# Scores and value products side by side, output projection in pairs, exponential before the values' copy

## The edit

TensorE takes the value products of a quad directly after the scores of another one, in every even step, where the key projection (or in step 0 the query projection) stood between them. In step 0 the query projection now follows both. The output projection runs as two calls of two tiles each (steps 5 and 7), both tiles side by side in one PSUM bank, in place of four calls in steps 5, 5, 6 and 7; VectorE adds two tiles behind each call. On ScalarE the copies of the value products come ahead of the keys' copy, and the exponential ahead of the values' copy.

```diff
--- before.py
+++ after.py
@@ -476,6 +476,16 @@
             dve.wait_ge(self.resid, g + 1)
         dve.tensor_tensor(self.xr[:, t, :], bank[:, 0:DIM], self.xr[:, t, :], ALU.add).then_inc(self.added, 1)
 
+    def add_pair(self, dve, bank, g, t):
+
+        g = g + self.done
+        dve.wait_ge(self.multiplied, TILES * g + t + 2)
+        if t == 0:
+            dve.wait_ge(self.resid, g + 1)
+        for i in range(2):
+            dve.tensor_tensor(self.xr[:, t + i, :], bank[:, i * DIM:(i + 1) * DIM], self.xr[:, t + i, :], ALU.add)\
+               .then_inc(self.added, 1)
+
 
 def attention(nc, loads, ln, self_ctx, ff_ctx, self_w, cross_w, ff_matrices, x1, x2, x3, ctx_dram, identity, wos, bos, early,
               late_loads):
@@ -659,18 +669,18 @@
                                 context_hi(g - GROUPS, c)
                     if front:
                         queries_in(g, s)
+                    if not late and three:
+                        output(*before(g, x, 3), 0)
+                        if x != 3:
+                            output(*before(g, x, 3), 1)
                     if s == 7 and front:
                         output(g, 0, 1)
                     if front:
                         keys_in(g, s)
-                    if not late and three:
-                        output(*before(g, x, 3), 0)
-                        if x != 3:
-                            output(*before(g, x, 3), 1)
+                    if not late and one:
+                        sm.exponential(act, *before(g, x, 1), 64 ** -0.5)
                     if front:
                         values_in(g, s)
-                    if not late and one:
-                        sm.exponential(act, *before(g, x, 1), 64 ** -0.5)
                     splitters[stage].at(m, s, lambda n: splitters[stage].round_hi(act, n))
 
             over_stages(act, body)
@@ -686,8 +696,7 @@
                         for part in range(2):
                             ln.rest_lo(dve, x_bank, g, part)
                     if s == 6 and tail:
-                        ln.add(dve, sm.y, g - 1, 1)
-                        ln.add(dve, sm.y, g - 1, 2)
+                        ln.add_pair(dve, sm.y, g - 1, 0)
                     if s == 0 and front and stage:
                         for c in range(2):
                             dve.wait_ge(c_rounded, 2 * (g - GROUPS) + c + 1)
@@ -701,8 +710,8 @@
                     if late and one:
                         sm.add_up(dve, *before(g, x, 1))
                         sm.invert(dve, *before(g, x, 1))
-                    if s in (5, 7) and tail:
-                        ln.add(dve, sm.y, g - 1, {5: 0, 7: 3}[s])
+                    if s == 7 and tail:
+                        ln.add_pair(dve, sm.y, g - 1, 2)
                     if front and s in (2, 3):
                         for t in (2 * (s - 2), 2 * (s - 2) + 1):
                             ln.statistics(dve, g + 1, t)
@@ -806,16 +815,16 @@
                                                  sm.placed[w % 2][rows, :, 8 * r + 4 * c + 2 * z + t, :], start=True, stop=True)
                 end.then_inc(sm.valued, 1)
 
-            def project_out(g, t):
-                z, t2 = divmod(t, 2)
+            def project_out(g, z):
                 pe.wait_ge(o_in, 2 * (g * QUADS + 4) + 1 + z)
-                pe.wait_ge(ln.added, TILES * (g + ln.done) + t)
-                for u in range(UNITS):
-                    w, r = divmod(u, 2)
-                    block = slice((2 * r + t2) * P, (2 * r + t2 + 1) * P)
-                    end = pe.matmul(sm.y[:, 0:DIM], outs[:, 2 * w + z, block], wo_sb[:, u, :],
-                                     start=u == 0, stop=u == UNITS - 1)
-                end.then_inc(ln.multiplied, 1)
+                pe.wait_ge(ln.added, TILES * (g + ln.done) + 2 * z)
+                for t in range(2):
+                    for u in range(UNITS):
+                        w, r = divmod(u, 2)
+                        block = slice((2 * r + t) * P, (2 * r + t + 1) * P)
+                        end = pe.matmul(sm.y[:, t * DIM:(t + 1) * DIM], outs[:, 2 * w + z, block], wo_sb[:, u, :],
+                                         start=u == 0, stop=u == UNITS - 1)
+                    end.then_inc(ln.multiplied, 1)
 
             def turn(g, part):
 
@@ -850,20 +859,16 @@
                         project_queries(g, s)
                     if s == 4 and g in (1, GROUPS + 1):
                         pe.wait_ge(loads.loaded, loaded[g // GROUPS])
-                    if s in (5, 6, 7) and tail:
-                        project_out(g - 1, {5: 0, 6: 2, 7: 3}[s])
+                    if s in (5, 7) and tail:
+                        project_out(g - 1, (s - 5) // 2)
                     if not late and one:
                         score(*before(g, x, 1))
+                    if not late and three:
+                        times_values(*before(g, x, 3))
                     if s == 0 and front:
                         project_queries(g, s)
-                    if s == 0 and tail:
-                        times_values(*before(g, x, 3))
                     if front:
                         project_keys(g, s)
-                    if s in (2, 4, 6, 8) and three:
-                        times_values(*before(g, x, 3))
-                    if s == 5 and tail:
-                        project_out(g - 1, 1)
                     if front:
                         project_values(g, s)
```

## The computation

```python
def _attention(x, ctx, wq, wk, wv, wo, bo):
    ...
    q = (x @ wq).reshape(B, N, HEADS, DHEAD).transpose(0, 2, 1, 3)
    k = (ctx @ wk).reshape(B, M, HEADS, DHEAD).transpose(0, 2, 1, 3)
    v = (ctx @ wv).reshape(B, M, HEADS, DHEAD).transpose(0, 2, 1, 3)
    sim = jnp.einsum('bhid,bhjd->bhij', q, k) * SCALE
    attn = jax.nn.softmax(sim, axis=-1)
    out = jnp.einsum('bhij,bhjd->bhid', attn, v)
    out = out.transpose(0, 2, 1, 3).reshape(B, N, INNER)
    return out @ wo + bo
n = _layer_norm(x, ln1_g, ln1_b)
x = x + _attention(n, n, a1_wq, a1_wk, a1_wv, a1_wo, a1_bo)
n = _layer_norm(x, ln2_g, ln2_b)
x = x + _attention(n, context, a2_wq, a2_wk, a2_wv, a2_wo, a2_bo)
```

## Where the time went without the edit

| what | before |
|---|---|
| time, median of 3 runs (range) | 2666.64 us (2659.68 to 2668.98) |
| the profiled execution, its time | 2663.56 us |
| its span | 2661.6 us |
| TensorE matmuls busy | 2566.5 us (96%) |
| VectorE busy | 1606.2 us (60%) |
| ScalarE busy | 1316.5 us (49%) |
| GpSimd busy | 826.6 us (31%) |
| one values' copy, L633 (ScalarE) | 603 ns |
| one exponential, L264 (ScalarE) | 1055 ns |

### Its profile

How to read it: one execution, slowest core, us unless ns; L and a number is a source line. 1 busy time by engine, 2 the same in 40 slices (tenths; PEclk the granted TensorE clock), 3 DMA queues, 4 the chain that set the end, 5 groups by cost and what they waited for, 6 DMA issues and landing times. The chain is left out here.

```text
span 2661.6 us, 89216 instructions
## 1 busy us (share of the span) xinstructions
PE 2566.5 (96%) x37888; PEld 2125.8 (80%) x37888; DVE 1606.2 (60%) x2449; ACT 1316.5 (49%) x2318; POOL 826.6 (31%) x584
## 2 busy tenths in 40 slices
PE   7989999889999999999999999999999999979999
PEld 5767777678888888888888888888888888868887
DVE  5998878576656665566656555555555555535554
ACT  5766766455545554555444444444444444422222
POOL 3434444232323232323222222222222222214443
PEclk8999999899999999999999999999999999989999
DMA  2221212233222322322233222222222222222221
GB/s 70 77 70 58 60 48 63 74 83 80 70 63 73 75 68 63 75 72 71 76 87 93 69 69 70 67 64 68 74 72 69 65 65 69 58 50 59 60 60 55
DMA packets 194350, 181.84 MB, mean 68 GB/s; under 512 B 25568, under 2 KB 153056, under 8 KB 194016
## 3 DMA queue, kind: packets, MB, share of 16 engines
q1 hardware_dynamic: 185376, 166.94, 24.1%
q10 hardware_dynamic: 8640, 9.70, 1.3%
HBM read 71.69 MB, written 20.97 MB: 35 GB/s over the span
## 5 line engine op out<-in xcount | busy, mean ns | idle before, releaser
L269 POOL TENSOR_TENSOR att_sm_e<-att_sm_e,att_sm_inverse 128x1024 f32<-128x1024 f32 x160 | 305.8, 1911 | 1343.2 <-DVE att_sm_inverse L260 1343.2
L625 ACT ACTIVATE att_keys<-att_sm_proj 128x512 f32<-128x512 f32 x320 | 191.9, 600 | 486.3 <-PE att_sm_proj L750 486.3
L816 PEld LDWEIGHTS att_sm_y<-att_wo,att_outs 128*128 128x128 f32 x2560 | 362.5, 191 | 19.6 <-issue 8.7
L816 PE MATMUL att_sm_y<-att_wo,att_outs 128*128 128x160 f32 x2560 | 371.5, 300 | 6.3 <-DVE ln_xr L477 5.6
L253 DVE TENSOR_REDUCE att_sm_total<-att_sm_e 128x16 f32<-128x1024 f32 x160 | 195.1, 1219 | 283.6 <-ACT att_sm_e L264 283.5
L633 ACT ACTIVATE att_values<-att_sm_proj 128x512 f32<-128x512 f32 x320 | 192.9, 603 | 215.4 <-PE att_sm_proj L769 214.6
L289 DVE STREAM_TRANSPOSE att_sm_e<-att_sm_e 128x1024 f32<-128x1024 f32 x160 | 198.7, 1242 | 138.0 <-POOL att_sm_e L269 131.7
L646 ACT ACTIVATE att_outs<-att_sm_out 128x512 f32<-128x512 f32 x320 | 177.3, 597 | 129.6 <-PE att_sm_out L804 80.1
L618 ACT ACTIVATE att_queries<-att_sm_proj 128x512 f32<-128x512 f32 x320 | 190.2, 594 | 95.7 <-PE att_sm_proj L730 95.7
L236 DVE TENSOR_REDUCE att_sm_top<-att_sm_scores 128x16 f32<-128x1024 f32 x160 | 191.3, 1196 | 56.6 <-PE att_sm_scores L785 56.2
L804 PEld LDWEIGHTS att_sm_out<-att_sm_placed,att_values 64*64 64x64 f32 x10240 | 166.1, 136 | 70.9 <-issue 55.2
(11 more groups left out here) (175 smaller groups left out, 5544.8 us busy)
## 6 DMA issues: line engine op xcount, KB each, us to landing
att_sm_placed<-att_sm_e SPq DMA_DIRECT2D x1280, 64.0 KB
x<-ln_xr SPq DMA_DIRECT2D x48, 320.0 KB, 2.4
ln_x<-x SPq DMA_DIRECT2D x48, 320.0 KB, 3.1
ln_xr<-x SPq DMA_DIRECT2D x48, 320.0 KB, 3.2
ip_c_x<-in_ctx SPq DMA_DIRECT2D x16, 512.0 KB, 4.8
att_c_x<-in_ctx SPq DMA_DIRECT2D x16, 512.0 KB, 4.2
ip_x<-in_x SPq DMA_DIRECT2D x16, 320.0 KB, 5.2
ln_xr<-in_x SPq DMA_DIRECT2D x16, 320.0 KB, 3.5
```

What stands on the lines that cost most here:

```text
L269: pool.tensor_tensor(e, e, self.inverse[:].rearrange("p r q -> p (r q)").unsqueeze(2).broadcast_to([P, 16, 64]), ALU.mult).then_inc(self.n ...
L625: act.activation(keys[s % RING][:], sm.proj[1][:], ACT.Copy).then_inc(k_in, 1)
L816: end = pe.matmul(sm.y[:, 0:DIM], outs[:, 2 * w + z, block], wo_sb[:, u, :], start=u == 0, stop=u == UNITS - 1)
```

## On the chip

Faster: a run takes 1.8% less time than it did.

The changed kernel takes 2617.84 us (median of 4 runs, 2613.96 to 2621.71) against 2667.64 us for the kernel before (now 4 runs, 2659.68 to 2668.98); the ratio is 0.9818, with a 95% interval of 0.9805 to 0.983. That is 49.8 us faster. The profiled execution after took 2613.96 us, with a span of 2611.9 us.

A forecast was written before the change was run, and what follows sets the result against it. The prediction took the matrix engine to set the pace in both attention stages. From 2667 us it took 34 us for side-by-side blocks and 6 us for paired output projections, added 8 us for the exponential: 2635 us, range 2618 to 2654.

The forecast's parts named there:

- the main mechanism: Both attention stages: the matrix engine sets the pace, so scores and value products side by side pay entry and exit once.
- The price of a visit: Borders of the small-matmul blocks: entry 0.10 and exit 0.11 us, saved for five quads in each of 32 groups, 34 us.
- The output projection in pairs: Output projection, two tiles at a time: two fewer borders per group at an estimated 0.1 us each, 6 us saved.
- the wait for the addition that used the same bank: Output projection: one addition waiting for the other's bank goes away; it held the engine only a few us in all.
- The exponential ahead of the values' copy: Self-attention value projection: stalls of 0.4 and 0.6 us in two quads, up to 16 us over 16 groups, 8 counted.

## Afterwards

### Why the prediction was right, and what it mis-sized

The prediction was 2635 us, 2618 to 2654, faster; 2617.84 us is faster, and lies 0.16 us below the lower end of that range. The direction and the main mechanism held, and the gain was 49.8 us where 32 us was forecast. The main cause of the 49.8 us is what the prediction named first: the matrix engine sets the pace in the attention stages, and it now visits the small 64x64 tiles once per quad (four heads) in place of twice. With the side-by-side order alone the kernel took 2619.11 us against 2662.51. With one visit more per quad than before, and the same matmuls, it took 2714.01 us against 2662.51.

Below, a steady group is one of the 16 groups of 512 tokens of an attention stage, away from the stage's ends.

- **The price of a visit was mis-sized.** The prediction took 0.21 us, the delays of the large matmul before the block and of the one behind it, 34 us for 160 visits. Measured, five visits fewer made a steady cross-attention group 1.74 us shorter with the side-by-side order alone and 1.76 us with the whole change, 0.35 us a visit; for 160 visits that makes 56 us, an estimate. The step that failed was to take the block of 64 small matmuls as pure work: of its 1.09 us, part is its own start and end. Adjacent, the two blocks take 0.98 and 1.04 us. The trace of the kernel before could have shown it: at the pace in the middle of a block, 64 small matmuls need about 0.92 us, an estimate. With the side-by-side order alone 43.4 us came through. In self-attention a steady group gave 1.45 us and not 1.74, and the waits for probabilities that had not landed rose from 13.8 to 19.4 us; 16 steady groups of each kind would give 51 us, an estimate, and what took the rest in the groups that are not steady stays open.
- **The output projection in pairs: right in size by luck, wrong in cause.** The prediction took 6 us from two borders fewer per group. The pairing alone saved 6.5 us (2656.01 us against 2662.51), but a steady group did not get shorter at all: 40 matmuls take 5.32 us, as much as two calls of 20 at 2.61 us each and one 0.10 us border. The exit's 0.10 us was real, but the first 20 matmuls of a call take 0.10 us less than the next 20, which the prediction did not look at. What went was the wait for the addition that used the same bank (5.6 us, now 0.7 us), all outside of the steady groups; the prediction saw this wait and left it out of the sum.
- **The exponential ahead of the values' copy: the stall is there, its net price about as said.** The prediction counted waits of 0.4 and 0.6 us in the first two quads of a self-attention group and none in cross-attention, and half of 16 us as loss. The trace shows 0.50 and 0.45 us in these two quads, and none in a steady cross-attention group. With the exponential put back behind the copy the steady self-attention group is 0.5 us shorter (51.5 us against 52.0) and not 1 us, since other waits return, above all for probabilities that have not landed (14.0 us in all with the exponential ahead, 22.7 us with it put back). Over 16 groups 0.5 us makes 8 us, an estimate. The medians of the two kernels on one chip differ by 5.5 us, 2620.1 and 2614.63, with overlapping intervals, so that a loss of a few microseconds is likely but not shown by the times alone.

The differences measured one at a time, 43.4 us for the side-by-side order, 6.5 us for the pairing and -5.5 us for the exponential, sum to 44.4 us. That is near the whole (49.8 us at first, 46.1 us when it was run again); these two differ by nearly 4 us themselves, so the rest is not resolved.

### What to carry to other kernels

Where the matrix engine is the limit, count how often it goes from full-size matmuls to small tiles and back, and put blocks of the same small shape next to each other. Price such a visit from the steady pace inside the block, not from the gaps around it. Moving the exponential ahead of a copy on ScalarE freed one wait here and lengthened another: look at both before keeping such a move.

### What the runs showed of the hardware

A visit to the 64x64 tiles costs 0.34 to 0.35 us here in a steady cross-attention group, whether a visit goes away because two blocks of 64 small matmuls are joined or one comes in because a block is split into two of 32. At its borders the weight loads don't run ahead: the first small load comes after 0.37 us without a load, and between two adjacent blocks of the same tile size the loads go on without a gap. The Trainium skill's page "TensorEngine Tiling (Array Packing)", section "Key Properties", says that changing the tiling mode, not just the tile, drains TensorE. The loads and the three orders measured here agree with that, with about 0.35 us as the price; no run here changes the tile size alone, so that the tiling mode is the reason was not shown by itself.

Going between the 128x160 matmuls of the output projection and the 128x512 ones of the projections, with full-size tiles in both, has no net price here: a call of 20 takes 2.61 us and 0.10 us at its exit, and 20 matmuls more in the same call take 2.71 us.
